# More product buffers, passthrough transposes ahead of W2, a shared activation table, and norms four groups ahead in a four-layer image kernel

## The chip, the cores and the metric

One core of a Trainium2 chip runs the whole program. The metric is the device time of one execution in microseconds (us), the median of several.

## What is computed

Two images of 64 x 64 tokens with 256 channels pass through four layers, all in float32:

```python
# layers 0 and 2, "triangle" (H = 8 heads of d_k = 32)
q, k, v1, v2 = x @ Wq, x @ Wk, x @ Wv1, x @ Wv2            # (B, N, N, H, d_k)
att = softmax(einsum('bilhd,bljhd->biljh', q, k) / sqrt(d_k), axis=2)
out = einsum('biljh,bilhd,bljhd->bijhd', att, v1, v2)
h   = layer_norm(x + out @ Wo, ln_agg_g, ln_agg_b)
x   = layer_norm(relu(h @ W1 + b1) @ W2 + b2 + h, ln_out_g, ln_out_b)
# layer 1, global attention over the 4096 tokens of an image
xn  = layer_norm(x, ln_gamma, ln_beta); x = xn + attention(xn) @ w_p + b_p
# layer 3, depthwise 3x3 convolution, centre tap zero, plus x
```

## The kernel before, in words

The program is written engine by engine. Each engine has its own list of instructions, in the order of the code; semaphores, counted in tables such as `after(n)`, tie them together. Nothing reorders them.

**The triangle layers.** For each image a score phase (16 groups of four rows) fills `scores` and `v2`. Then the pair loop takes two rows of tokens at a time, 32 pairs an image. One step n works on four pairs at once: it prepares pair n+1 (`prep`: exponentials, softmax, transposes of the probabilities, V1), makes the products of pair n (`units`), and takes pair n-1 through Wo, the first norm and W1 (`dense`) and pair n-2 through W2 and the second norm (`last`). The products of a pair are 16 units of 16 channels: `UNITS = "DDDPDPDPDPDDPDPD"` says that VectorE (DVE) makes ten and GpSimd (POOL) six. Each unit is a 128x1024 elementwise product of `v2` with the probabilities, written to `prod_d` or `prod_p` (two buffers each), which TensorE (PE) then contracts with the diagonal of V1 in 16 small matmuls (L573). A buffer is free when PE has finished the unit that was in it (`product_free`).

PE's order in a step is: units 0 and 1, Wo (L588), units 2 to 5, W2 (L599) with the residual h added by two float32 matmuls of `hT` with the identity `eye` (L602), units 6 to 8, the transposes of the next pair's input (L612), units 9 and 10, the transposes of its probabilities (L625), unit 11, V1 (L633), the transposes of the normed rows (L639), units 12 to 15, W1 (L649). The norms take their square root on ScalarE (ACT, L686) and the reciprocal and one Newton step on DVE (L800 to L810); `hn` and `on`, the two normed results, are scaled copies on ACT (L694, L706). The output is then multiplied by `out_g` and gets `out_b` on POOL (L843, L845), and the sync engine (SP) stores it (L531).

**The global layer.** Before the attention of an image, 8 groups of 512 tokens are normed. Per group: DVE takes moments (L1072, L1077), ACT a square root (L1174), DVE finishes the inverse (`inverse`, L1083 to L1092), ACT writes `centred` (L1185), POOL multiplies by gamma and adds beta (L1119, L1122), PE transposes (L1140) and makes Q (L1149) and V (L1156), ACT and DVE split K and V into high and low parts (L1171, L1100, L1191, L1108). The body for group g does all parts of the norm of group g+3.

**The convolution.** 16 groups of eight rows are loaded, transposed on PE (L1488), copied by ACT into a padded image and two flat copies (L1525 to L1529), summed on DVE (L1571) and finished on PE (L1501, L1504).

## Time and profile before

| what | value |
|---|---|
| time before, median of 3 runs | 4797.53 us (4789.62 to 4798.88) |
| profiled execution: time, span | 4795.72 us, 4793.9 us |
| PE, DVE, ACT, POOL busy over the span | 93%, 71%, 52%, 45% |
| mean granted PE clock | 0.969 |
| pair loops | 146 to 690, 831 to 1367, 3430 to 3974, 4113 to 4658 us |
| global layer | 1373 to about 3285 us |
| convolution | 4658 to 4794 us |

The shares are means over stages of different kinds: in the pair loops POOL is nearly always busy, and in the global attention nearly never. What a change is worth is read in the stage that it touches. "Busy" for PE is modelled from pipelined matmuls, so starts of rows are a better measure than durations: the time from one row's start to the next row's start is what the first one costs.

### The profile page before, as it was taken

How to read it: one execution, taken by the hardware profiler on the slowest of the kernel's cores; microseconds unless marked ns; L12 is line 12 of the kernel's file. 1: busy time of each engine (PE TensorE's matmuls, PEld its weight loads, DVE VectorE, ACT ScalarE, POOL GpSimd, SP SyncE). 2: the span in 40 equal slices, each digit the busy share in tenths (PEclk: the TensorE clock that was granted, in tenths of full speed). 3: DMA queues.
4: the chain of work that ended last, by engine and by line, in shares of the span. 5: the costliest groups of instructions: out<-in, count | busy, mean ns of one | idle time of the engine just before them, and what ended most of it. 6: DMA issues, size and time to landing. Idle time of an engine off the chain costs nothing. (4 is left out here: it accounts for less than half of the span.)

```text
span 4793.9 us, 211499 instructions
## 1 busy us (share of the span) xinstructions
PE 4481.8 (93%) x88368; PEld 3832.5 (80%) x88368; DVE 3391.9 (71%) x5582; ACT 2487.0 (52%) x6340; POOL 2179.2 (45%) x1192
## 2 busy tenths in 40 slices
PE   8899978999958999999789999998899997899979
PEld 7788867788857888888678888887788886788869
DVE  3799953899945666666656666664599982699968
ACT  4577744667734443434343443433467663577754
POOL 0799950999942000000210000000399990699960
PEclk9999989999979999999899999999999998999989
DMA  3000011000022000000210000002100003000013
GB/s 92 20 25 25 24 57 55 23 24 25 25 64 73 17 13 16 16 14 15 65 60 13 16 13 16 16 12 66 39 26 24 25 23 87 25 24 25 25 49 111
DMA packets 189079, 165.90 MB, mean 35 GB/s; under 512 B 26576, under 2 KB 183760, under 8 KB 188880
## 3 DMA queue, kind: packets, MB, share of 16 engines
q1 hardware_dynamic: 188880, 163.09, 11.2%
q8 instruction: 143, 2.34, 0.2%
q14 instruction: 56, 0.46, 0.0%
HBM read 112.69 MB, written 50.33 MB: 34 GB/s over the span
## 5 line engine op out<-in xcount | busy, mean ns | idle before, releaser
L830 POOL TENSOR_TENSOR tri_work<-tri_v,tri_work 128x1024 f32<-128x1024 f32 x768 | 1803.2, 2377 | 63.0 <-PE tri_psum L573 60.5
L749 DVE TENSOR_TENSOR tri_work<-tri_v,tri_psum 128x1024 f32<-128x1024 f32 x1280 | 1505.1, 1216 | 176.2 <-PE tri_psum L573 162.1
L573 PE MATMUL tri_psum<-tri_work 128*32 128x64 f32 x65536 | 1111.7, 221 | 39.9 <-issue 17.1
L573 PEld LDWEIGHTS tri_psum<-tri_work 128*32 128x32 f32 x65536 | 968.9, 110 | 199.8 <-DVE tri_work L749 73.1
L1320 ACT ACTIVATE global_work<-global_psum,global_work 128x512 f32<-128x512 f32 x512 | 351.6, 687 | 935.0 <-PE global_psum L1270 935.0
L1289 PE MATMUL global_psum<-global_v_parts,global_pT_high 128*128 128x512 f32 x2048 | 774.6, 414 | 8.1 <-DVE global_pT_low L1381 4.6
L1363 DVE TENSOR_REDUCE global_work<-global_work 128x1 f32<-128x512 f32 x512 | 349.5, 683 | 445.5 <-ACT global_work L1320 445.5
L1402 POOL TENSOR_TENSOR global_work<-global_work,global_bp 128x256 f32<-128x256 f32 x64 | 47.1, 736 | 1329.0 <-DVE global_work L1357 1329.0
L1292 PE MATMUL global_psum<-global_v_parts,global_pT_low 128*128 128x256 f32 x2048 | 574.7, 281 | 0.0
L1289 PEld LDWEIGHTS global_psum<-global_v_parts,global_pT_high 128*128 128x128 f32 x2048 | 385.8, 188 | 103.7 <-DVE global_pT_low L1381 23.2
L1270 PE MATMUL global_psum<-global_k_high,global_q_high 128*128 128x512 f32 x1024 | 421.6, 412 | 12.1 <-DVE global_q_low L1340 12.1
L1270 PE MATMUL global_psum<-global_k_high,global_q_low 128*128 128x512 f32 x1024 | 404.3, 395 | 0.0
L1270 PE MATMUL global_psum<-global_k_low,global_q_high 128*128 128x512 f32 x1024 | 403.6, 394 | 0.0
L1292 PEld LDWEIGHTS global_psum<-global_v_parts,global_pT_low 128*128 128x128 f32 x2048 | 388.7, 190 | 2.6
L1381 DVE TENSOR_TENSOR global_pT_low<-global_psum,global_pT_high 128x512 fp32r<-128x512 f32 x512 | 354.1, 692 | 17.6
L156 DVE CAST global_pT_high<-global_psum 128x512 fp32r<-128x512 f32 x512 | 349.9, 683 | 18.2 <-PE global_psum L1280 18.2
L1328 ACT ACTIVATE global_work<-global_work 128x1024 f32<-128x1024 f32 x256 | 291.4, 1141 | 47.0 <-DVE global_work L1369 47.0
L675 ACT ACTIVATE tri_psum<-tri_scores,tri_neg_max 128x64 f32 (+1 forms) x1024 | 306.9, 300 | 11.7 <-PEq L267 10.3
L1280 PE MATMUL global_psum<-eye,global_work 128*128 128x128 f32 x2048 | 307.4, 273 | 4.9 <-ACT global_work L1328 4.9
L837 POOL MEMSET tri_work<- 128x8192 f32 x4 | 27.7, 6926 | 624.8 <-POOLq L267 624.8
L1280 PEld LDWEIGHTS global_psum<-eye,global_work 128*128 128x128 f32 x2048 | 254.0, 141 | 67.0 <-ACT global_work L1328 5.8
L686 ACT ACT_TABLE_LOAD x120 | 154.0, 1283 | 260.1 <-DVE tri_psum L793 260.1
(160 smaller groups left out, 7091.1 us busy)
## 6 DMA issues: line engine op xcount, KB each, us to landing
tri_work<-in_x SPq DMA_DIRECT2D x192, 128.0 KB, 2.0
tri_work<-x SPq DMA_DIRECT2D x192, 128.0 KB, 2.0
x<-tri_work SPq DMA_DIRECT2D x128, 128.0 KB, 1.7
tri_work<-in_x SPq DMA_DIRECT2D x128, 64.0 KB, 2.2
global_work<-x SPq DMA_DIRECT2D x16, 512.0 KB, 4.3
xn<-global_work SPq DMA_DIRECT2D x16, 512.0 KB, 4.9
qT<-global_work SPq DMA_DIRECT2D x32, 256.0 KB, 2.2
global_work<-qT SPq DMA_DIRECT2D x64, 128.0 KB, 2.2
```

The costliest lines, as they stand in the source:

```text
L156: return lib.tensor_copy(to, of)
L573: mm = nc.tensor.matmul(psum[32 * g:32 * g + 32, OW, to:to + N], v1_diag[:, at_diag:at_diag + 32], src[:, at_ * N:at_ * N + N], start=(u = ...
L675: ins = nc.scalar.activation(psum[:, T, c * N:c * N + N], scores_i[:, r, bass.ds((i + 1) * 2 + ii, 1), :].rearrange("p a l -> p (a l)"), A ...
L749: nc.vector.tensor_tensor(prod_d[k % 2].rearrange("p (d j) -> p d j", d=CU), v2[:, c:c + CU, :], psum[:, A[n.slot], head * N:(head + 1) * ...
L830: nc.gpsimd.tensor_tensor(prod_p[k % 2].rearrange("p (d j) -> p d j", d=CU), v2[:, c:c + CU, :], a_sb[n.slot][:, h * N:(h + 1) * N].unsque ...
L1270: mm = nc.tensor.matmul(psum[:, SB[c % 2], :], q_part[:, nxt.slot, k, :], k_part[:, k, keys], start=(k == 0 and at_ == 0), stop=(k == KC - ...
L1280: mm = nc.tensor.transpose(psum[:, TB[c % 2], t * P:t * P + P], rows[n.slot][:, c * BANK + t * P:c * BANK + (t + 1) * P], eye)
L1289: nc.tensor.matmul(psum[:, O[n.slot], :], pT_high[:, c % PT_SLOTS, t * P:t * P + P], v_parts[:, kt, :], start=(kt == 0), stop=False, skip_ ...
L1292: mm = nc.tensor.matmul(psum[:, O[n.slot], 0:E], pT_low[:, c % PT_SLOTS, t * P:t * P + P], v_high[:, kt, :], start=False, stop=(kt == KT - ...
L1320: nc.scalar.activation(rows[nxt.slot][:, c * BANK:(c + 1) * BANK], psum[:, SB[c % 2], :], ACT.Identity, bias=row_shift[nxt.slot]).then_inc ...
L1363: nc.vector.tensor_reduce(maxima[:, c:c + 1], rows[nxt.slot][:, c * BANK:(c + 1) * BANK], AX_X, ALU.max).then_inc(s["chunk_max"], 1)
L1381: nc.vector.tensor_tensor(pT_low[:, c % PT_SLOTS, :], psum[:, TB[c % 2], :], pT_high[:, c % PT_SLOTS, :].bitcast(F32), ALU.subtract).then_ ...
```

## The change

It has five parts.

- Triangle layers: five buffers for DVE's products and three for POOL's, where there were two of each.
- Triangle layers, PE: the residual h enters the second norm's bank first, by two matmuls in transpose mode, and the four matmuls of W2 accumulate on it. The transposes of the next pair's input stand behind unit 10, directly ahead of those of the probabilities.
- Triangle layers, norms: ACT computes Ln and then Exp(-0.5 x) in place of a square root, and one table of activation functions that holds both is loaded once a pair loop. DVE's reciprocal goes. The chain on DVE has four instructions where it had five.
- Outputs: in layer 0 ACT writes the normed rows back to PSUM, DVE multiplies them by `out_g` between its units 8 and 9, and POOL still adds `out_b`. In layer 2 neither is done; the convolution's copies of the image apply weight and bias (Copy becomes Identity with a scale and a bias from memory), and two small loads fetch them.
- Global layer: the moments and the inverse are computed for group g+4, behind the low part of K; ACT's `centred` is written for group g+3 with what the step before left, directly behind the high part of K.

```diff
+D_BUFFERS, P_BUFFERS = 5, 3
...
-            nc.scalar.activation(root, var_of, ACT.Sqrt, bias=eps).then_inc(s["root"], 1)
+            nc.scalar.activation(log, var_of, ACT.Ln, bias=eps).then_inc(s["log"], 1)
+            act.wait_ge(s["log"], after_root(n, 1, 1))
+            nc.scalar.activation(near, log, ACT.Exp, scale=-0.5).then_inc(s["root"], 1)
...
-            act.wait_ge(s["out_stored"], after(old - 1, 16))
-            nc.scalar.activation(on, psum[:, X, 0:E], ACT.Identity, bias=shift[:, 1:2], scale=rstd[:, 1:2]
+            if not scaled:
+                act.wait_ge(s["out_stored"], after(old - 1, 16))
+            nc.scalar.activation(on_psum if scaled else on, psum[:, X, 0:E], ACT.Identity, ...
...
+                    nc.scalar.preload_act_table_set("natural_log_exp_and_others")
...
-            nc.vector.reciprocal(near, root).then_inc(s["rstd"], 1)
...
                         if units:
                             unit(n, 8)
+                        if last and scaled:
+                            dve.wait_ge(s["on_ready"], after(old))
+                            dve.wait_ge(s["out_stored"], after(old - 1, 16))
+                            nc.vector.tensor_tensor(on, on_psum, out_g[:, :], ALU.mult).then_inc(s["scaled"], 1)
+                        if units:
                             unit(n, 9)
...
-                        if last:
-                            pool.wait_ge(s["on_ready"], after(old))
-                            nc.gpsimd.tensor_tensor(on, on, out_g[:, :], ALU.mult).then_inc(s["scaled"], 1)
+                        if last and scaled:
                             pool.wait_ge(s["scaled"], after(old))
...
-            ins = nc.scalar.activation(img[:, k, lines, 1:N + 1], both[:, k], ACT.Copy)
+            ins = nc.scalar.activation(img[:, k, lines, 1:N + 1], both[:, k], ACT.Identity, bias=norm_b[:, k:k + 1], scale=norm_g[:, k:k + 1])
...
-        triangle_layer(nc, consts, x2, l2, x3, "tri2")
+        triangle_layer(nc, consts, x2, l2, x3, "tri2", False)
```

On PE, in the pair loop, this stands from W2 to the probabilities' transposes before (L573 is a unit, `tri_work` the products, `tri_w` W2; `eye` marks the residual, the input and the probabilities in this order):

```order
L599 MATMUL tri_psum<-tri_w,tri_work 128x256 x4
L602 MATMUL tri_psum<-eye,tri_work 128x128 x2
...
L573 MATMUL tri_psum<-tri_work 32x64 x16
L609 ISA
L612 MATMUL tri_psum<-eye,tri_work 128x128 x2
L561 REGISTER_ALU
L573 MATMUL tri_psum<-tri_work 32x64 x16
...
L625 MATMUL tri_psum<-eye,tri_work 128x2x64 x4
```

and this after the change (L575 is the unit, L601 the residual, L604 W2, L614 the input's and L623 the probabilities' transposes):

```order
L601 MATMUL tri_psum<-eye,tri_work 128x128 x2
L604 MATMUL tri_psum<-tri_w,tri_work 128x256 x4
...
L575 MATMUL tri_psum<-tri_work 32x64 x16
L611 ISA
L614 MATMUL tri_psum<-eye,tri_work 128x128 x2
...
L623 MATMUL tri_psum<-eye,tri_work 128x2x64 x4
```

The residual has moved ahead of W2, and no unit stands between the two groups of transposes.

On DVE, in layer 0's pair loop, the end of a step after the change (L808 and L810 are the last two of the norm's chain, L751 is a unit; before, the two units stood next to each other):

```order
L808 SCALAR_TENSOR_TENSOR tri_small<-tri_psum,tri_small 128x2
L809 REGISTER_ALU
L810 SCALAR_TENSOR_TENSOR tri_small<-tri_psum,tri_small 128x2
...
L751 TENSOR_TENSOR tri_work<-tri_v,tri_psum 128x1024
L815 ISA
L816 TENSOR_TENSOR tri_work<-tri_psum,tri_out_g 128x256
...
L751 TENSOR_TENSOR tri_work<-tri_v,tri_psum 128x1024
```

What is new is the wait (L815) for ACT's result, and the multiplication behind it.

On DVE, in the global layer's loop over groups, before (L1072 and L1077 are the moments of group g+3, L1100 the low part of K of group g+1, L1083 to L1092 the inverse of group g+3) and below it after (L1101 the low part of K, L1075 and L1080 the moments, L1086 to L1095 the inverse of group g+4):

```order
L1072 BN_STATS global_work<-global_work 128x6 x4
...
L1077 BN_AGGR global_work<-global_work 128x2 x4
...
L1100 TENSOR_TENSOR global_k_low<-global_psum,global_k_high 128x2x512
L1083 RECIPROCAL global_work<-global_work 128x4
L1084 ISA
L1085 SCALAR_TENSOR_TENSOR global_work<-global_work 128x4
```

```order
L1101 TENSOR_TENSOR global_k_low<-global_psum,global_k_high 128x2x512
L1072 ISA
L1073 ISA
L1075 BN_STATS global_work<-global_work 128x6 x4
...
L1080 BN_AGGR global_work<-global_work 128x2 x4
L1086 RECIPROCAL global_work<-global_work 128x4
L1087 ISA
L1088 SCALAR_TENSOR_TENSOR global_work<-global_work 128x4
```

The low part of K no longer stands behind the moments, which wait for a load.

## Rows read from the trace of the kernel before

**Rows 1.** Busy time of each engine in two stretches, with PE's granted clock.

```profile
core 0: us, PE busy (x) PEld busy (x) DVE busy (x) ACT busy (x) POOL busy (x), PEclk, DMA share, GB/s
187.00:640.00 453.00, 451.24 (x15900) 389.87 (x15903) 409.98 (x630) 319.01 (x1003) 440.70 (x228) 1.00 0.08 25
...
4658.00:4794.00 136.00, 119.51 (x1024) 118.02 (x1024) 108.62 (x169) 64.95 (x118) 0.00 (x0) 0.93 0.39 125
```

**Rows 2.** Waits from 200 to 640 us, PE's weight loads and DVE: total us, times, longest.

```profile
PEld tri_psum L573 <- DVE tri_work L749: 13.8, 55, 0.3
...
DVE tri_work L749 <- PE tri_psum L573: 32.5, 29, 1.4
```

**Rows 3.** POOL in time, one step: start us, us, row, idle before it.

```profile
393.32 4.71 POOL L830 TENSOR_TENSOR tri_work<-tri_v,tri_work 128x1024 f32<-128x1024 f32 x2
398.24 9.37 POOL L830 TENSOR_TENSOR tri_work<-tri_v,tri_work 128x1024 f32<-128x1024 f32 x4 [0.21 <-PE tri_psum L573]
407.57 0.73 POOL L843 TENSOR_TENSOR tri_work<-tri_work,tri_out_g 128x256 f32<-128x256 f32 x1
...
409.07 4.72 POOL L830 TENSOR_TENSOR tri_work<-tri_v,tri_work 128x1024 f32<-128x1024 f32 x2
```

**Rows 4.** PE in time, the pieces of a step that the change touches.

```profile
402.94 0.44 PE L612 MATMUL tri_psum<-eye,tri_work 128*128 128x128 f32 x2
403.31 1.10 PE L573 MATMUL tri_psum<-tri_work 128*32 128x64 f32 x64
404.34 0.66 PE L625 MATMUL tri_psum<-eye,tri_work 128*128 128x128 f32 x4
404.92 0.65 PE L573 MATMUL tri_psum<-tri_work 128*32 128x64 f32 x32
...
416.68 0.61 PE L602 MATMUL tri_psum<-eye,tri_work 128*128 128x128 f32 x4
417.22 0.99 PE L573 MATMUL tri_psum<-tri_work 128*32 128x64 f32 x56
```

**Rows 5.** DVE in time, the same step.

```profile
404.62 0.15 DVE L800 RECIPROCAL tri_small<-tri_small 128x2 f32<-128x2 f32 x1
...
405.41 0.16 DVE L810 SCALAR_TENSOR_TENSOR tri_small<-tri_psum,tri_small 128x2 f32<-128x2 f32 x1
405.51 4.80 DVE L749 TENSOR_TENSOR tri_work<-tri_v,tri_psum 128x1024 f32<-128x1024 f32 x4
411.41 2.35 DVE L749 TENSOR_TENSOR tri_work<-tri_v,tri_psum 128x1024 f32<-128x1024 f32 x2 [1.10 <-PE tri_psum L573]
413.68 0.43 DVE L767 TENSOR_TENSOR tri_psum<-tri_psum,tri_work 128x256 f32<-128x256 f32 x1
414.02 2.34 DVE L749 TENSOR_TENSOR tri_work<-tri_v,tri_psum 128x1024 f32<-128x1024 f32 x2
```

**Rows 6.** ACT in time, its two normed results in the same step.

```profile
405.61 0.56 ACT L694 ACTIVATE tri_work<-tri_psum,tri_small 128x256 f32<-128x256 f32 x1 [1.26 <-DVE tri_small L810]
...
406.63 0.56 ACT L706 ACTIVATE tri_work<-tri_psum,tri_small 128x256 f32<-128x256 f32 x1
```

**Rows 7.** POOL in time, the start and the end of image 0's pair loop.

```profile
160.16 14.06 POOL L830 TENSOR_TENSOR tri_work<-tri_v,tri_work 128x1024 f32<-128x1024 f32 x6 [1.49 <-PE tri_psum L573]
...
683.99 0.72 POOL L845 TENSOR_TENSOR tri_work<-tri_work,tri_out_b 128x256 f32<-128x256 f32 x1
```

**Rows 8.** POOL's first, fourth and last of eight gamma products, image 1.

```profile
2353.05 2.34 POOL L1119 TENSOR_TENSOR global_work<-global_work,global_gamma 128x1024 f32<-128x1024 f32 x1 [56.31 <-ACT global_work L1185]
...
2375.01 2.39 POOL L1119 TENSOR_TENSOR global_work<-global_work,global_gamma 128x1024 f32<-128x1024 f32 x1 [2.49 <-ACT global_work L1185]
...
2413.76 2.38 POOL L1119 TENSOR_TENSOR global_work<-global_work,global_gamma 128x1024 f32<-128x1024 f32 x1 [4.29 <-ACT global_work L1185]
```

**Rows 9.** DVE in time, two ops of the global inverse, POOL busy and POOL idle.

```profile
2355.64 2.19 DVE L1090 SCALAR_TENSOR_TENSOR global_work<-global_work 128x4 f32<-128x4 f32 x1
...
2391.49 0.16 DVE L1090 SCALAR_TENSOR_TENSOR global_work<-global_work 128x4 f32<-128x4 f32 x1
```

**Rows 10.** A plain copy of 128x256 on ACT: count, busy us, mean ns, idle before.

```profile
L690 ACT ACTIVATE tri_work<-tri_psum 128x256 f32<-128x256 f32 x128 | 48.2, 377 | 28.5 <-PE tri_psum L612 28.2
```

More of the change, by code:

```diff
@@ L201, in triangle_layer @@
         v1_diag = part(E * 32)
-        prod_d = [part(CU * N) for _ in range(2)]
-        prod_p = [part(CU * N) for _ in range(2)]
+        prod_d = [part(CU * N) for _ in range(D_BUFFERS)]
+        prod_p = [part(CU * N) for _ in range(P_BUFFERS)]
         a_sb = [part(HPOOL * N) for _ in range(2)]
@@ L212, in triangle_layer @@
         stats1, stats2 = small[:, 48:54], small[:, 54:60]
-        root, near, rstd, shift = (small[:, 60 + 2 * k:62 + 2 * k] for k in range(4))
+        log, near, rstd, shift = (small[:, 60 + 2 * k:62 + 2 * k] for k in range(4))
         eps = small[:, 70:71]
@@ L1039, in _ @@
                     half = b * (G // 2)
-                    for g in range(3):
+                    for g in range(4):
                         load(Step(half, g), g)
@@ L1092, in inverse, with body @@
                         nc.vector.scalar_tensor_tensor(shift, mean_of, -1.0, rstd, ALU.mult, ALU.mult).then_inc(s["rstd"], 1)
-                    def body(g, i, norms, ahead, now):
-                        if norms:
-                            moments(g + 3)
+                    def body(g, i, norms, centre, ahead, now):
                         if ahead:
@@ L1102, in body @@
                         if norms:
-                            inverse(g + 3)
+                            moments(g + 4)
+                            inverse(g + 4)
                         if now:
@@ L1133, in _, with body @@
                 def _(pe):
-                    def body(g, i, norms, ahead, now):
+                    def body(g, i, ahead, now):
                         if ahead:
@@ L1171, in body @@
                             nc.scalar.activation(k_high[:, :, keys], xT_psum(g + 1), ACT.Copy).then_inc(s["k_high"], 1)
-                        if norms:
-                            act.wait_ge(s["mean"], after(g + 3))
-                            nc.scalar.activation(root, mv.rearrange("p (t a) -> p a t", a=2)[:, 1], ACT.Sqrt, bias=eps).then_inc(s["root"], 1)
+                        if centre:
+                            act.wait_ge(s["rstd"], after(g + 3, 5))
+                            act.wait_ge(s["scaled"], after(g + 2))
+                            for t in range(T4):
+                                ins = nc.scalar.activation(centred[:, t, :], x_in[(g + 3).slot][:, t, :], ACT.Identity,
+                                                           bias=shift[:, t:t + 1], scale=rstd[:, t:t + 1])
+                            ins.then_inc(s["centred"], 1)
                         if now:
@@ L1181, in body @@
                         if norms:
-                            act.wait_ge(s["rstd"], after(g + 3, 5))
-                            act.wait_ge(s["scaled"], after(g + 2))
-                            for t in range(T4):
-                                ins = nc.scalar.activation(centred[:, t, :], x_in[(g + 3).slot][:, t, :], ACT.Identity,
-                                                           bias=shift[:, t:t + 1], scale=rstd[:, t:t + 1])
-                            ins.then_inc(s["centred"], 1)
+                            act.wait_ge(s["mean"], after(g + 4))
+                            nc.scalar.activation(root, mv.rearrange("p (t a) -> p a t", a=2)[:, 1], ACT.Sqrt, bias=eps).then_inc(s["root"], 1)
                         if now:
@@ L1429, in conv_layer @@
         tap = sb("tap", [P, KC, 9])
+        norm_g, norm_b = sb("weight", [P, KC]), sb("bias", [P, KC])
         diag = sb("diag", [P, KC, len(DIAG), P])
@@ L1468, in _ @@
                     sp.dma_start(tap[:, k, :], taps.rearrange("a b (k p) -> k p (a b)", p=P)[k], allow_slow_non_contiguous=True).then_inc(taps_in, 16)
+                for dst, src in ((norm_g, weight), (norm_b, bias)):
+                    sp.dma_start(dst[:, :], src.rearrange("(k p) -> p k", p=P), allow_slow_non_contiguous=True).then_inc(norm_in, 16)
                 for g in range(2, 6):
```

93 lines of the change are left out of this document (45 added, 48 removed).

## The prediction

> **What bounds the kernel now.** The change touches five stages, so I read busy time by stretch first, then the waits and single steps in time within each stretch.
>
> In the pair loops the first thing to see is that PE has nearly no idle time: 451.24 of 453 us, at a granted clock of 1.00 (2.4 GHz) [rows 1]. The four loops take 544, 536, 544 and 545 us, so they are 45% of the span, and what PE saves there is saved. The second thing is that POOL is just as full. It makes six products and the two output products back to back; one step lasts from 393.32 to 409.07, which is 15.75 us, with a single gap of 0.21 us [rows 3]. DVE is the one with slack: before its third unit it waits 1.10 us for PE to give a buffer back, once a step [rows 5], 32.5 us over 28 steps [rows 2]. So PE and POOL are both at their limit at 15.75 us a step, DVE follows at 14.65 us of its own, and to gain, PE and POOL must both get shorter, which is what the change's two halves do.
>
> In the global layer the norm sets the pace. POOL's gamma products start 7.3 us apart for the first groups (2353.05 to 2375.01, three intervals) and 9.7 us apart for the last four intervals (2375.01 to 2413.76) [rows 8]; POOL works 4.8 us of each. In the convolution PE is busy 119.51 of 136 us [rows 1].
>
> **The pair loop, PE.** Three terms, all on the path.
>
> The two residual matmuls took from 416.68 to 417.22, 0.54 us. A pair of 128x128 transposes in the same step took from 402.94 to 403.31, 0.37 us with the bubble behind it [rows 4]. Saved: 0.17 us. TensorE: Matmul & The Clock Gate, section Terms, in the Trainium skill says that float32 in transpose mode goes four times faster; by that the pair would take an estimated 0.14 us and save 0.40. No row here shows it so fast, and the sum goes by the row. Over 128 pairs that is 22 us by the row and 51 by the page.
>
> Two transposes cost 0.37 us and four cost 0.58 (404.34 to 404.92) [rows 4], so one more costs 0.105. Six in a row cost 0.79 instead of 0.95. Saved: 0.16 us. What waits for the moved pair is ACT's copy of it (L690), and V1 (L633) waits for that. The pair now ends about 1 us later, but V1 still has four transposes and a unit ahead of it, some 1.1 us, against a copy of 0.38 us [rows 10]: hidden, with little to spare.
>
> With five buffers DVE no longer has to wait until PE gives up unit 0 before it makes unit 2. PE's weight loads waited 13.8 us for DVE over 28 steps, 0.49 us a step [rows 2]. Part of that lies under matmuls still running, and part of it is only the bubble behind transposes. The bounds are 0 and 0.49; I take 0.20, nearer to the low end.
>
> PE's own step becomes 15.75 - 0.17 - 0.16 - 0.20 = 15.22 us, with bounds 14.93 and 15.42.
>
> **The pair loop, layer 2.** POOL loses both output products, 1.50 us (407.57 to 409.07), and with a third buffer the gap of 0.21: 14.04 us. DVE loses the reciprocal, 0.2 us from its start to the next op: about 14.45 plus waits. Both are below 15.22, so PE sets the step. The saving is 0.53 us for 2 x 32 pairs, **34 us** (21 to 52).
>
> **The pair loop, layer 0.** POOL keeps one product: 14.04 + 0.75 = 14.8 us. DVE gets one. A product of this shape with one operand in PSUM costs 0.34 us from its start to the next (413.68 to 414.02) [rows 5]. It also waits for ACT's result. ACT starts `hn` 0.20 us after DVE's last norm op starts (405.41, 405.61) and finishes the second result at 406.63 + 0.56 = 407.19 [rows 5, 6], 1.78 us after that op's start. DVE has only unit 8 to do meanwhile, about 1.3 us. So DVE stands about 0.5 us in each step, and unit 9, units 0 to 3 of the next pair and everything else on DVE are queued behind that wait; PE's last unit of the pair needs unit 9. DVE's step: 14.65 - 0.2 + 0.34 + 0.5 = 15.3 us, and the 0.1 us that PE and DVE lose to each other, now that both are close to the limit, makes 15.4 (an estimate). That is above PE's 15.22, so in layer 0 DVE becomes the bound. The saving is 0.35 us for 64 pairs, **22 us**. Bounds: 0 if DVE needs 15.75 again; 0.65 x 64 = 41 if the wait costs nothing.
>
> **ACT.** The two table loads a step and the square root go, Ln and Exp of two elements come. ACT waited for DVE and PE before and after, so nothing is added for it. In the loop the result arrives long before DVE asks for it.
>
> **Starts and ends of the four loops.** At the start PE waits for POOL, and POOL stood 1.49 us for a buffer [rows 7]; the third buffer takes that away: 4 x 1.5 = 6 us. At the end the store followed POOL's two products (the last starts at 683.99 and takes 0.72 [rows 7]): layer 2 loses both, 1.5 us for each image, and layer 0 exchanges one of 0.75 for one of 0.4. With the residual's 0.17 in two last steps of each loop: 6 + 3 + 0.7 + 1.4, **11 us** (4 to 16). The new table load at a loop's start takes the place of time in which ACT waits for PE, so I put it at nothing; uncovered it would cost the length of one load, four times, which the low bound holds.
>
> **The global layer.** In the last groups before, the low part of K stood behind the moments, and the moments behind a load. Now the moments have a whole step more for the load. The step is then bounded by the ring POOL, last op of the inverse, `centred`, POOL, which is what the first groups show: 7.3 us. There DVE's small ops with POOL busy took 2.19 us where they take 0.16 with POOL idle [rows 9], as they end only when POOL's product does. With the denser schedule this comes back in each step. I take 7.6 us a step: (9.7 - 7.6) x 4 intervals x 2 images = **17 us** (0 to 20).
>
> **The convolution.** An ACT copy of 128x256 takes 377 ns, and with a scale and a bias from memory 560 ns [rows 6, 10]: 0.18 us more. Before DVE's first sum eight such copies stand in a row, so the start gets 8 x 0.18 = **1.5 us later**. In the steady part ACT has six such copies a group, 1.1 us, which lie under PE. The two weight loads are issued ahead of ACT's first copy and arrive about when it starts; late, they cost under 1 us.
>
> **Sum.** 34 + 22 + 11 + 17 - 1.5 = 82.5 us. The profiled execution took 4795.72 us and the median is 4797.53, so 4795.7 - 82.5 = 4713.2 and, with the 1.8 us between them, **4715 us**.
>
> **The rivals.**
>
> *DVE's new wait eats layer 0's gain, or POOL's lock eats the global layer's.* For the first speaks that DVE had only 1.10 us of slack and gets 0.34 of work, a wait, and a place in PE's path; against it that five buffers let it run ahead. Price 22 us: 4737. For the second speaks that two such blocked ops a step add 2 x (2.19 - 0.16) = 4.1 us to DVE's step [rows 9], more than the 2.1 us that the new order is to save; against it that the first groups have such ops and run at 7.3 [rows 8]. Price 17 us: 4732. Both: 4754. In SBUF: State Buffer, section Who interferes with whom, the Trainium skill says that a DVE instruction with two SBUF inputs is blocked for a whole GpSimd instruction that reads SBUF. By that the small ops of the inverse stand behind POOL in each step, as this rival has it. By that rule, the trace agrees [rows 9]. Chance that one or both hold mostly: 0.22, for 4737 to 4760.
>
> *PE loses its waits altogether.* If the 0.49 us go and DVE hides the wait in layer 0, the steps are 14.93 and 15.1: 52 + 41 + 11 + 17 - 1.5 = 119.5 us less, 4678. For it: the whole 0.49 us is put down to DVE in the rows of waits [rows 2]. Against it: part of such a wait lies under matmuls still running. Chance 0.20, for 4664 to 4692.
>
> *Slower than before: the granted clock.* In the loop it was 1.00 with PE busy without a break; in the convolution, with PE busy 88% of the time, it was 0.93 [rows 1]. If DVE now paces PE in layer 0, and PE has gaps and six transposes together, the clock could fall to 1.2 GHz for a part of each step. A step of 15.22 us grows by 0.15 us for each 1% of mean clock, 19 us over 128 pairs. The gain of 82.5 is gone when the mean in the loops is below about 0.957, and at 0.94 the time is 4830. Against it: the gaps would be 0.2 us in 15.4. Chance 0.03.
>
> *The change does nothing that counts*, because POOL or DVE still holds PE at 15.75 for another reason (a chain from the exponentials to `a_copy` that the buffers don't shorten). Then only the ends and the global layer change: within 0.2% of before, or just faster. Chance 0.05, 0.03 of it within 0.2%.
>
> **How the numbers follow.** The forecast has 0.50, for 4692 to 4737. The range holds it and most of the two neighbours: 4682 to 4758. About 0.2% (10 us) is what a measurement of this kernel can tell from no change. Faster by more: 0.94; within: 0.03; slower: 0.03.
>
> **What would show it.** In the changed profile: PE's residual pair at 0.37 us and ahead of W2; six transposes in one piece of about 0.8 us; steps, read from one start of Wo to the next, of 15.2 us in layer 2 and 15.4 in layer 0; in layer 0 a wait of about 0.5 us on DVE for ACT ahead of the new product, none of 1.1 us before unit 2, and POOL idle about 0.6 us a step; gamma products 7.3 to 7.9 us apart in all groups; no table load inside the pair loops; DVE's first sum in the convolution 1.5 us later after the first load. I am wrong if the steps in layer 0 stay at 15.75, if PE waits at the transposes of the normed rows because `hn` comes late, or if the clock in the loops is below 0.98.

## The result, and the profile after

The changed kernel takes 4772.39 us, median of 5 runs (4766.53 to 4776.37), beside 4797.53 us (4789.62 to 4799.12) for the kernel before: a ratio of 0.9948, 95% interval 0.9934 to 0.9963. The forecast was 4715 us, with a range of 4682 to 4758. So the sign was right, 25 us came instead of 82.5, and the time is outside the range.

Where the time went, from the first instruction of each stage to that of the next (profiled executions, 4793.9 and 4770.4 us of span):

| stage | before | after | measured | forecast |
|---|---|---|---|---|
| layer 0 | 1373.3 | 1380.8 | +7.5 | about -28 |
| global layer | 1916.6 | 1910.6 | -6.0 | -17 |
| layer 2 | 1368.2 | 1341.1 | -27.1 | about -39 |
| convolution | 135.8 | 138.0 | +2.1 | +1.5 |

Layer 0, in which I saw 22 us and some 6 at starts and ends, has become slower. Busy time by stretch of the kernel after, to be held against [rows 1]; the second row is a stretch of layer 2:

```profile
core 0: us, PE busy (x) PEld busy (x) DVE busy (x) ACT busy (x) POOL busy (x), PEclk, DMA share, GB/s
187.00:640.00 453.00, 439.04 (x15676) 374.64 (x15668) 412.02 (x620) 250.74 (x969) 416.28 (x199) 1.00 0.08 25
3460.00:3900.00 440.00, 435.44 (x15764) 375.60 (x15768) 403.32 (x599) 251.53 (x962) 402.02 (x172) 1.00 0.08 26
```

In layer 0 PE now has 14 us of idle time in 453, where it had 2; in layer 2 it is nearly full. The granted clock is 1.00 (2.4 GHz) in both loops, as before, so it explains nothing. The waits of layer 0 after (200 to 640 us; total, times, longest), the answer to [rows 2]:

```profile
POOL tri_work L848 <- DVE tri_work L816: 35.2, 28, 2.9
PEld tri_psum L575 <- DVE tri_work L751: 30.4, 82, 0.9
...
DVE tri_work L816 <- ACT tri_psum L707: 16.1, 28, 0.6
DVE tri_psum L769 <- PE tri_psum L590: 13.6, 28, 1.1
PE tri_psum L575 <- DVE tri_work L751: 10.8, 28, 0.7
```

No engine is full, and there are waits in both directions: PE for DVE's products, DVE for PE's Wo (L590). That is the mark of a ring: a chain of work that leads from one engine through others back to the same instruction a step later, so that its length is the step. The steps, one start of Wo to the next, are 15.84 and 16.01 us by turns in layer 0 (mean 15.92) and 15.34 or 15.35 in layer 2; they were 15.76 in both. Only 27 of the 31 intervals of a loop have this length; the first two and the last two lie between 14.6 and 18.5 us before and after.

DVE in time, one step of layer 0 after, against [rows 5] (start, us, row, idle before it):

```profile
401.19 0.43 DVE L769 TENSOR_TENSOR tri_psum<-tri_psum,tri_work 128x256 f32<-128x256 f32 x1 [0.46 <-PE tri_psum L590]
401.53 2.34 DVE L751 TENSOR_TENSOR tri_work<-tri_v,tri_psum 128x1024 f32<-128x1024 f32 x2
...
405.72 2.35 DVE L751 TENSOR_TENSOR tri_work<-tri_v,tri_psum 128x1024 f32<-128x1024 f32 x2
...
408.58 0.16 DVE L810 SCALAR_TENSOR_TENSOR tri_small<-tri_psum,tri_small 128x2 f32<-128x2 f32 x1
408.68 1.22 DVE L751 TENSOR_TENSOR tri_work<-tri_v,tri_psum 128x1024 f32<-128x1024 f32 x1
410.48 0.42 DVE L816 TENSOR_TENSOR tri_work<-tri_psum,tri_out_g 128x256 f32<-128x256 f32 x1 [0.58 <-ACT tri_psum L707]
410.82 5.74 DVE L751 TENSOR_TENSOR tri_work<-tri_v,tri_psum 128x1024 f32<-128x1024 f32 x5
417.03 0.43 DVE L769 TENSOR_TENSOR tri_psum<-tri_psum,tri_work 128x256 f32<-128x256 f32 x1 [0.47 <-PE tri_psum L590]
```

PE in the same step, against [rows 4]:

```profile
402.85 0.44 PE L601 MATMUL tri_psum<-eye,tri_work 128*128 128x128 f32 x2
403.12 1.89 PE L604 MATMUL tri_psum<-tri_w,tri_work 128*128 128x256 f32 x8
404.94 2.71 PE L575 MATMUL tri_psum<-tri_work 128*32 128x64 f32 x160
407.58 0.44 PE L614 MATMUL tri_psum<-eye,tri_work 128*128 128x128 f32 x2
407.86 0.60 PE L623 MATMUL tri_psum<-eye,tri_work 128*128 128x128 f32 x4
408.39 0.65 PE L575 MATMUL tri_psum<-tri_work 128*32 128x64 f32 x32
...
412.08 0.65 PE L575 MATMUL tri_psum<-tri_work 128*32 128x64 f32 x32 [0.29 <-DVE tri_work L751]
412.67 2.05 PE L647 MATMUL tri_psum<-tri_work,tri_w 128*128 128x128 f32 x16
414.65 1.10 PE L575 MATMUL tri_psum<-tri_work 128*32 128x64 f32 x64
415.68 1.13 PE L590 MATMUL tri_psum<-tri_wo,tri_work 128*128 128x256 f32 x4
```

Read together they show the ring that I had missed. DVE's residual sum (401.19) waits for Wo. From it DVE works through units 4 to 7, softmax and moments, the norm's operations, unit 8, the wait for ACT, the output product and unit 9, which is done when PE starts the pair's last unit at 412.08. PE takes that unit, W1, two units of the next pair and Wo, and only then can the next residual sum start, at 417.03. 10.89 us on DVE and 4.95 on PE are 15.84 us, one of the two alternating steps. PE and DVE have the same period, and nothing that either does elsewhere shortens it. (Units 8 and 9 are DVE's own count; on PE the pair's units are counted over both makers.)

POOL in the same step, against [rows 3]:

```profile
395.16 0.73 POOL L848 TENSOR_TENSOR tri_work<-tri_work,tri_out_b 128x256 f32<-128x256 f32 x1 [1.26 <-DVE tri_work L816]
395.85 14.05 POOL L835 TENSOR_TENSOR tri_work<-tri_v,tri_work 128x1024 f32<-128x1024 f32 x6
410.98 0.73 POOL L848 TENSOR_TENSOR tri_work<-tri_work,tri_out_b 128x256 f32<-128x256 f32 x1 [1.08 <-DVE tri_work L816]
```

It no longer bounds anything: six products in 14.05 us, and a wait for DVE's product.

### The profile page after: what moved, and what is told of

It is laid out like the page before. It is cut to its first block and busy times, and to the rows that moved or that the text cites. A ratio compares the mean times of both kernels' runs of the same rounds, so it can differ in the third digit from the quotient of the medians.

```text
span 4770.4 us, 210527 instructions
## 1 busy us (share of the span) xinstructions
PE 4422.0 (93%) x88112; PEld 3769.6 (79%) x88112; DVE 3418.4 (72%) x5514; ACT 2237.7 (47%) x6240; POOL 2043.9 (43%) x1000
## 5 line engine op out<-in xcount | busy, mean ns | idle before, releaser
L751 DVE TENSOR_TENSOR tri_work<-tri_v,tri_psum 128x1024 f32<-128x1024 f32 x1280 | 1486.3, 1215 | 15.2 <-ACT tri_psum L701 15.1
L575 PE MATMUL tri_psum<-tri_work 128*32 128x64 f32 x65536 | 1103.1, 221 | 75.6 <-issue 36.8
L575 PEld LDWEIGHTS tri_psum<-tri_work 128*32 128x32 f32 x65536 | 965.5, 110 | 254.6 <-issue 149.2
L157 DVE CAST global_pT_high<-global_psum 128x512 fp32r<-128x512 f32 x512 | 350.1, 684 | 18.5 <-PE global_psum L1282 18.5
L673 ACT ACTIVATE tri_psum<-tri_scores,tri_neg_max 128x64 f32 (+1 forms) x1024 | 326.2, 319 | 0.0
L647 PE MATMUL tri_psum<-tri_work,tri_w 128*128 128x128 f32 x2048 | 268.5, 285 | 5.0 <-ACT tri_work L713 3.6
```

Of the source, the lines that this page charges most:

```text
L157: return lib.tensor_copy(to, of)
L575: mm = nc.tensor.matmul(psum[32 * g:32 * g + 32, OW, to:to + N], v1_diag[:, at_diag:at_diag + 32], src[:, at_ * N:at_ * N + N], start=(u = ...
L673: ins = nc.scalar.activation(psum[:, T, c * N:c * N + N], scores_i[:, r, bass.ds((i + 1) * 2 + ii, 1), :].rearrange("p a l -> p (a l)"), A ...
L751: nc.vector.tensor_tensor(prod_d[k % D_BUFFERS].rearrange("p (d j) -> p d j", d=CU), v2[:, c:c + CU, :], psum[:, A[n.slot], head * N:(head ...
```

## The experiments

Fifteen kernels, each in 5 rounds beside the kernel before, which took 4798.1, 4798.6, 4799.75 and 4799.86 us in the four groups. Steps are means over the steady intervals of one profiled execution, in us, without the first two and the last two of a loop.

| kernel | us | ratio to before (95%) | step, layer 0 | step, layer 2 |
|---|---|---|---|---|
| after | 4772.39 | 0.9948 (0.9934 to 0.9963) | 15.92 | 15.34 |
| e1 product behind unit 9 | 4738.16 | 0.9872 (0.9857 to 0.9887) | 15.34 | 15.34 |
| e2 layer 0's product on POOL | 4752.2 | 0.9903 (0.9888 to 0.9918) | 15.5 | 15.34 |
| e3 product ahead of unit 8 | 4839.14 | 1.0081 (1.0067 to 1.0095) | 17.05 | 15.34 |
| e4 = e1, 2 and 2 buffers | 4798.97 | 1.0000 (0.9991 to 1.0009) | 15.86 | 15.87 |
| e9 = e1, 2 and 3 | 4801.36 | 1.0006 (0.9997 to 1.0014) | 15.87 | 15.87 |
| e10 = e1, 5 and 2 | 4788.12 | 0.9971 (0.9959 to 0.9983) | 15.75 | 15.75 |
| e5 = e1, residual as before | 4777.25 | 0.9956 (0.9943 to 0.9969) | 15.61 | 15.61 |
| e6 = e1, pair as before | 4741.44 | 0.9875 (0.9861 to 0.9889) | 15.35 | 15.35 |
| e7 = e1, square root | 4779.48 | 0.9955 (0.9940 to 0.9970) | 15.68 | 15.73 |
| e14 = e6 and e7 together | 4756.85 | 0.9907 (0.9892 to 0.9922) | 15.56 | 15.52 |
| e15 = e6 and e4 together | 4781.52 | 0.9963 (0.9949 to 0.9976) | 15.75 | 15.76 |
| e12 before with 5 and 3 | 4779.64 | 0.9956 (0.9943 to 0.9969) | 15.61 | 15.61 |
| e8 = e1, global as before | 4743.77 | 0.9890 (0.9875 to 0.9904) | 15.34 | 15.34 |
| e11 = e1, norm loads first | 4737.51 | 0.9871 (0.9857 to 0.9886) | 15.34 | 15.34 |
| e13 = e11, `centred` late | 4743.35 | 0.9886 (0.9871 to 0.9901) | 15.34 | 15.34 |

**Is it the ring?** e1, in DVE's stream:

```diff
                         if units:
                             unit(n, 8)
+                            unit(n, 9)
                         if last and scaled:
                             ...tensor_tensor(on, on_psum, out_g...)
-                        if units:
-                            unit(n, 9)
```

> The changed kernel, with layer 0's output product on DVE moved from between units 8 and 9 to behind unit 9. In the changed kernel a layer 0 step takes 15.92 us. Ring theory: the step is held by a ring, residual sum on DVE, units 4 to 8, wait for ACT, product, unit 9 (10.84 us), then PE's last unit, W1, units 0 and 1, Wo (about 5.1 us), then the residual sum again. Moving the product and its wait (0.34 + 0.58 us) out of the ring leaves 15.0 us, below PE's own 15.35, so a layer 0 step takes 15.35 us and the kernel about 4772 - 64 x 0.57 = 4736 us. Load theory (DVE has simply too much to do in a step): only the wait of 0.58 us can go, the step stays above 15.5 and the kernel above 4750 us.

Measured 4738.16 us: the ring theory's number. The same work and the same product on the same engine, one place later, are worth 34 us. The global layer's first gamma product comes 32 us earlier (1381.3 instead of 1413.5), so nearly all of it is layer 0's, whose step falls to 15.34, the step of layer 2. What sets 15.34 is shown with e6 below. The waits of e1 in the same stretch:

```profile
PEld tri_psum L575 <- DVE tri_work L751: 12.3, 42, 0.3
...
DVE tri_work L817 <- ACT tri_psum L707: 0.4, 1, 0.4
```

The wait for ACT is gone, as unit 9 covers it, and PE waits less for DVE.

e2 puts that product back on POOL and has ACT write `on` in SBUF for layer 0 too.

> The changed kernel, with layer 0's output product back on POOL as before the change (ACT writes the normed rows to SBUF, POOL multiplies and adds). Ring theory: the ring loses the same 0.9 us, but POOL then has 6 products of 2.34 us and both output products, 14.04 + 1.50 = 15.54 us, so a layer 0 step takes 15.55 us and the kernel about 4749 us. Load theory: DVE is relieved of everything, the step falls to 15.35 or below and this kernel is faster than the one with the product behind unit 9.

Measured 4752.2 us, as the ring theory said; taking the product off DVE is no better than moving it, so DVE's load isn't the cause. The first four steady steps of each loop of layer 0 even take 15.33 or 15.34 us, e1's step, and only then does POOL, with its 15.54 us of work, hold them at 15.5. e3 is the dose in the other direction, the product ahead of unit 8.

> The changed kernel, with layer 0's output product moved the other way, ahead of unit 8, so that DVE's wait for ACT has nothing to hide it. Ring theory: the wait grows by what unit 8 hid, about 1.15 us, all of it in the ring: a layer 0 step takes about 17.05 us and the kernel about 4772 + 64 x 1.15 = 4846 us. Load theory: DVE's own work is the same, and what is lost in the wait is partly made up by shorter waits for Wo (0.49 us a step now): 16.5 us a step, 4812 us.

Measured 4839.14 us, 7 from the ring theory and 27 from the other. With nothing between the norm and the product, DVE waits for ACT all of that time, in each step (the waits of e3, 200 to 640 us):

```profile
DVE tri_work L814 <- ACT tri_psum L707: 43.4, 25, 1.7
PE tri_psum L575 <- DVE tri_work L751: 31.6, 25, 1.4
```

1.74 us instead of 0.58 a step, 1.16 more, and the step grew by 17.05 - 15.92 = 1.13: a wait on DVE ahead of unit 9 comes out in full.

**What the buffers are worth.** e4 is e1 with `D_BUFFERS, P_BUFFERS = 2, 2`.

> The kernel with the product behind unit 9, and two product buffers each for DVE and POOL, as before the change. If the buffers give what the prediction put them at, 0.2 us a step and 6 us at the starts of the loops, this kernel is 128 x 0.2 + 6 = 32 us slower than the one with five and three. If the waits before were only the slack of DVE against a busy PE, it is less than 10 us slower.

Measured 61 us slower than e1, twice what was expected, and level with the kernel before. Whose buffers?

```diff
-D_BUFFERS, P_BUFFERS = 5, 3
+D_BUFFERS, P_BUFFERS = 2, 3    # e9;  5, 2 for e10
```

> The kernel with layer 0's output product behind DVE's unit 9 (4738 us), with 2 buffers for DVE's products and 3 for POOL's. Base for the comparison: 5 and 3 buffers 4738 us, 2 and 2 buffers 4799 us, so 61 us or 0.45 us a step hang on the buffers, where the prediction had 0.20 us and put it on DVE's. Theory POOL: in the 2 and 2 kernel PE's weight loads waited for POOL's products (11.5 us in 27 steps) and hardly for DVE's, and POOL stood 1.7 us a step for a buffer, so it is POOL's third buffer that pays: 4738 to 4750 us here, steps of 15.34 to 15.45 us. Theory DVE (the prediction's): DVE waits 1.1 us a step for PE to give up unit 0 and is late with unit 2: 4775 to 4799 us, steps of 15.7 to 15.85 us.

> The same kernel with 5 buffers for DVE's products and 2 for POOL's. Theory POOL: 4785 to 4799 us, steps of 15.75 to 15.87 us, with POOL waiting about 1.7 us once a step for PE and PE's loads waiting for POOL. Theory DVE: 4738 to 4755 us, steps of 15.35 to 15.5 us. If each set of buffers is worth about half, both kernels come out near 4768 us.

Both theories fell, and so did their sum. Either small set alone takes nearly all: 63 and 50 us. (e10's nine runs lie between 4771.9 and 4792.09, wider than any other's; its profiled one is the shortest.) The waits say why. e9, with two for DVE (200 to 640 us):

```profile
DVE tri_work L751 <- PE tri_psum L575: 34.5, 28, 4.6
PEld tri_psum L575 <- DVE tri_work L751: 25.8, 55, 0.6
```

and e10, with two for POOL:

```profile
POOL tri_work L834 <- PE tri_psum L575: 27.2, 28, 2.0
PEld tri_psum L575 <- POOL tri_work L834: 15.8, 28, 0.6
```

Each is a ring of its own, maker to PE and back through the buffer, and the step is the longest ring, not a sum over them.

**The parts of PE's work, undone one at a time.** e5 puts the residual's two plain matmuls back behind W2; e6 moves the pair's two transposes back ahead of PE's units 9 and 10.

> The kernel with layer 0's output product behind DVE's unit 9 (4738 us), but with the residual behind W2 as two plain matmuls against the identity. Theory row: the pair of transposes takes 0.27 us from its start to W2's in the changed kernel and the two matmuls took 0.54, and PE bounds both layers now, so 0.27 x 128 = 35 us: 4773 us, steps of 15.6 us. Theory that the ring through DVE still bounds layer 0: the two matmuls lie in that ring as well, so the same there; the price could be as low as the prediction's 0.17 x 128 = 22 us, 4760 us, if the bubble behind the transposes is only moved.

> The kernel with layer 0's output product behind DVE's unit 9 (4738 us), but with the pair's two transposes back ahead of units 9 and 10, away from the four others. Theory of the prediction: two bubbles instead of one cost PE 0.16 us a step, 128 x 0.16 = 20 us: 4758 us, steps of 15.50 us. Theory that the move gains nothing in the whole, because five units in a row ask more of the products: 4738 us, steps of 15.34 us.

e5: 39 us slower and a step of 15.61, 0.27 more, in both layers: the row was right (402.85 to 403.12 above), the prediction's 0.17 too small.

e6: 3 us, and a step of 15.35, the same to 0.01. Merging the transposes, priced at 20 us, is worth nothing that the runs can show. But it does shorten PE's work. With the pair apart, PE goes from unit 6 to the end of the six transposes in 3.47 us (e6, layer 2):

```profile
3604.76 1.55 PE L575 MATMUL tri_psum<-tri_work 128*32 128x64 f32 x96
3606.24 0.44 PE L614 MATMUL tri_psum<-eye,tri_work 128*128 128x128 f32 x2
...
3608.23 0.65 PE L575 MATMUL tri_psum<-tri_work 128*32 128x64 f32 x32
```

With the five units in a row, the same work takes 3.46 us in e1 (3615.29 to 3618.75), and in it PE waits for DVE. DVE's product for PE's unit 10, the start of that unit, and the wait of PE's weight loads from 3460 to 3890 us:

```profile
3616.08 1.22 DVE L751 TENSOR_TENSOR tri_work<-tri_v,tri_psum 128x1024 f32<-128x1024 f32 x1
```

```profile
3617.36 0.65 PE L575 MATMUL tri_psum<-tri_work 128*32 128x64 f32 x32
```

```profile
PEld tri_psum L575 <- DVE tri_work L751: 6.6, 28, 0.2
```

The product ends at 3617.30, and the unit starts 0.71 us after the one before it, where the two units ahead of that took 0.45 each: 0.26 us lost, in each of the 28 steps. e6 has no such wait in this stretch. So the merge saves PE about 0.27 us (the transposes are shorter, and so are the units that now stand together), and PE gives it back waiting for unit 10. Wo starts at 3610.20 and DVE's residual sum at 3611.53; from there over its units 4 and 5, softmax and moments to the end of that product DVE has no idle time; then come PE's unit 10 and the rest of its step up to the next Wo (3625.55). This is a second ring, 15.35 us long, and it sets the 15.34 of layer 2. PE's own work in e1 is shorter by the wait, some 15.08 us (an estimate, 15.34 - 0.26). In e5, DVE's moments wait 0.25 us for the later residual, so the 0.27 lies on this path too.

**ACT's table loads**, which I had put at nothing:

```diff
-   nc.scalar.activation(log, var_of, ACT.Ln, bias=eps)
-   nc.scalar.activation(near, log, ACT.Exp, scale=-0.5)
+   nc.scalar.activation(log, var_of, ACT.Sqrt, bias=eps)
...
+   nc.vector.reciprocal(near, log)      # VectorE
```

> The kernel with layer 0's output product behind DVE's unit 9 (4738 us), but with the square root and the reciprocal in the place of Ln and Exp, so that ACT loads a table twice a step again (2.57 us) and DVE has 0.2 us more. Theory that ACT's loads lie in its waits (it waits 3.2 and 1.7 us a step for DVE and PE): within 0.1 us a step, 4735 to 4748 us. Theory that they are on the path now that PE is shorter: a step longer by up to 1.3 us for the load ahead of the root; above 4760 us.

Measured 41 us slower than e1: both theories missed, the first in kind, the second in size. ACT, DVE and PE of e7 in a step of layer 2:

```profile
3602.14 1.28 ACT L673 ACT_TABLE_LOAD   x1
3603.44 0.32 ACT L673 ACTIVATE tri_psum<-tri_scores,tri_neg_max 128x64 f32 x1
...
3608.26 1.28 ACT L684 ACT_TABLE_LOAD   x1 [2.05 <-DVE tri_psum L792]
```

```profile
3606.24 0.20 DVE L772 RECIPROCAL tri_small<-tri_small 128x8 f32<-128x8 f32 x1 [0.33 <-ACT tri_psum L673]
```

```profile
3609.37 0.65 PE L575 MATMUL tri_psum<-tri_work 128*32 128x64 f32 x32 [0.39 <-DVE tri_work L748]
```

ACT loads twice a step. The load ahead of the root (3608.26) comes behind ACT's wait for DVE and costs nothing here: DVE makes two products meanwhile and goes on with the norm at 3610.36 without a wait. The load ahead of the exponentials (3602.14) is on the path. The exponentials end at 3606.21, DVE's softmax waits 0.33 us for them, which it doesn't in e1, and the product behind the moments starts at 3608.09. It is the one for PE's unit 10, and PE stands 0.39 us for it in this step and 0.55 in the next. From PE's unit 10 over W1, the relu, the load, the exponentials, softmax and moments back to unit 10 is a third ring, and it holds the step at 15.65 and 15.82 us by turns. e7 also brings DVE's reciprocal back (0.2 us), but it stands behind that product, and DVE still waits 0.66 us for Wo in this step. A load costs 1.30 us here, from its start to the next activation. The Trainium skill (ScalarE: Activation LUTs, section What ACT_TABLE_LOAD costs) has 1.283 us for the load, which agrees, and a drain of 1.38 us with it, of which these rows show nothing: the relu ahead of the load ends at 3602.12.

**Do the merged transposes make the rest needed?** e14 and e15 undo two parts at once.

> Two undone together: the pair's two transposes back ahead of PE's units 9 and 10 (alone 4741 us, steps 15.35) and the square root back with its two table loads (alone 4779 us, steps 15.73). Theory that five units in a row are what makes the late norm cost, since PE comes to DVE's product behind the norm's operations one place earlier: much less than the 38 us, steps of 15.35 to 15.5 us, 4741 to 4760 us. Rival, a ring through ACT's table load ahead of the exponentials that does not contain the order of the units: 15.7 us steps, 4775 to 4782 us.

> Two undone together: the pair's two transposes back ahead of units 9 and 10 (alone 4741 us) and 2 and 2 buffers (alone 4799 us, steps 15.86). Theory that five units in a row are what needs the buffers: steps of 15.45 to 15.6 us, 4755 to 4770 us. Rival, that two buffers cost the same in either order: 15.8 us and more, 4795 us.

With the pair where it was, the square root costs 15 us instead of 41, and 2 and 2 buffers 40 instead of 61. So part of both prices belongs to the five units in a row, in which PE comes to unit 10, DVE's product behind the moments, without the pair's transposes ahead of it. The rest doesn't: e14's steps in layer 2 are 15.43 and 15.61 by turns, and e15's are 15.76. That last one is the kernel before's step, though PE has 0.27 us less to do: with two buffers each it is the buffers that set 15.76, and PE's shorter residual gains nothing. The time of e14 is the one of its first theory, with steps just above it; that of e15 lies between its two theories, so neither held.

**The buffers alone.** e12 is the kernel before with 5 and 3 buffers.

> The kernel before with one part of the change alone, 5 and 3 buffers for the products of DVE and POOL instead of 2 and 2. In the kernel before POOL needed 15.54 us a step beside its gap of 0.21 us, and PE 15.75. Theory of the prediction (PE gets 0.20 us back, POOL bounds it at 15.54): steps of 15.55 us, 108 x 0.2 = 22 us: 4775 us. Theory that PE's own work is 15.34 us with the new order, + 0.27 for the residual by matmuls, + 0.16 for the second bubble = 15.77: the buffers alone give nothing, 4793 to 4800 us, and the 61 us of the two buffer experiments are what the new order needs, not what it gains over before.

Measured 4779.64 us, 20 less, steps of 15.61: the first theory by its time. In PE's rows of a step no unit starts late any more (three in a row take 1.48 us and two 1.03, in e12 as in e6), so the limit is PE's own work with the old residual and the pair apart, 15.61, and not POOL's 15.54. In e6 that own work is 15.35; the difference is the residual's 0.27. ACT still loads two tables a step in this kernel, so at 15.61 and with the pair apart the loads are hidden.

**The global layer.** e8 is e1 with the norms three groups ahead in the old order.

> The kernel with layer 0's output product behind DVE's unit 9 (4738 us), but with the global layer's norms three groups ahead in the old order. Theory of the trace (gamma products 7.3 to 8.7 us apart instead of up to 9.7, but one more group paced by PE behind the last of them): the new order is worth 6 us in the whole layer, so 4742 to 4746 us; first to last gamma 61 us instead of 54, last gamma to last low part of V 18.6 us instead of 21.8. Theory of the prediction (17 us, and something else in after's layer lost 10 of them): 4755 us. Theory that the layer gains nothing: 4738 us.

Measured 5.6 us slower, as the trace had it. POOL's gamma products of after, image 1, the fourth to the last but for their second products, against [rows 8]:

```profile
2377.51 2.37 POOL L1121 TENSOR_TENSOR global_work<-global_work,global_gamma 128x1024 f32<-128x1024 f32 x1 [2.57 <-ACT global_work L1178]
...
2385.83 2.38 POOL L1121 TENSOR_TENSOR global_work<-global_work,global_gamma 128x1024 f32<-128x1024 f32 x1 [3.48 <-DMA xn<-global_work]
...
2393.49 2.40 POOL L1121 TENSOR_TENSOR global_work<-global_work,global_gamma 128x1024 f32<-128x1024 f32 x1 [2.80 <-DMA xn<-global_work]
...
2402.15 2.38 POOL L1121 TENSOR_TENSOR global_work<-global_work,global_gamma 128x1024 f32<-128x1024 f32 x1 [3.77 <-DMA xn<-global_work]
...
2409.57 2.39 POOL L1121 TENSOR_TENSOR global_work<-global_work,global_gamma 128x1024 f32<-128x1024 f32 x1 [2.56 <-ACT global_work L1178]
```

The last four intervals take 32.1 us instead of 38.8, so 6.7 us for each image. What ends POOL's wait in three of them is no longer ACT but the store of the normed rows, which has to leave its buffer. And the end gives 3.2 us back: the last low part of V starts 21.8 us after the last gamma product and not 18.6.

```profile
2432.36 1.22 DVE L1108 TENSOR_TENSOR global_v_parts<-global_psum,global_v_parts 128x1024 fp32r<-128x1024 f32 x1 [4.40 <-ACT global_v_parts L1191]
```

```profile
2431.40 1.23 DVE L1110 TENSOR_TENSOR global_v_parts<-global_psum,global_v_parts 128x1024 fp32r<-128x1024 f32 x1 [4.40 <-ACT global_v_parts L1193]
```

(Before and after.) Four low parts of V are left behind the last gamma product in both kernels. The first of them starts 1.0 us after it before and 3.2 us after, and the second follows 6.5 us later instead of 5.5: this fits gamma products that have run ahead of the rest of a group's work, so that only part of their lead is a gain. What paces that rest was not tested. e13 tried to get the 3 us back by moving `centred` behind the copies of Q in ACT's step.

> The kernel with layer 0's output product behind DVE's unit 9 and the convolution's norm loads first (4737.5 us), with the four `centred` operations of the global layer moved back behind the copies of Q, where they stood in the kernel before, in the same step. Theory that it is this place that makes the tail longer (last gamma to last low part of V 21.8 us, 18.6 before): 3 us less for each image, 4731 us. Rival, that the ring POOL, inverse, `centred`, POOL then waits for ACT's copies of Q in every step: gamma intervals of 8.5 us and more instead of 7.7, 4740 to 4750 us.

Measured 4743.35 us, 6 us slower than e11: the rival held in the time. The place of `centred` did set the tail, which is 19.0 us instead of 21.8, but two of image 1's intervals are now 10.8 us, with 6 us of waiting for ACT, and that costs more.

**The convolution.** e11 issues the two norm loads ahead of the taps.

> The kernel with layer 0's output product behind DVE's unit 9 (4738 us), with the convolution's weight and bias of the norm loaded ahead of the taps. Theory that ACT's first copy waited for these loads (their issue took 2.8 us and stood behind 2.0 us of the taps'): the copy starts some 1.5 to 2 us earlier and the convolution takes 136 us instead of 138: 4736 us. Rival, that the taps, now later, are what counts: 138 us still, 4738 us.

The weight's load and ACT's first copy in after:

```profile
4635.44 2.30 SPq L1474 DMA_DIRECT2D conv_weight<-in_L_conv_ln_out_g  x1
...
4639.98 1.45 ACT L1531 ACTIVATE conv_image<-conv_psum,conv_bias,conv_weight 128x512 f32<-128x512 f32 x2 [11.26 <-DMA conv_bias<-in_L_conv_ln_out_b]
```

From the stage's first load to DVE's first sum: 10.99 us before, 13.10 after, 11.96 in e11. But e11's stage is 137.7 us long against 138.0 in after and 138.4 in e1, which has after's convolution. Of the 1.1 us at the start, no more is left at the end than two executions differ by; DVE's longest wait for PE there is 2.7 us instead of 1.9. Its time equals e1's, as the rival had it.

e1 and e11 are the fastest versions here, 60 and 62 us below the kernel before of their groups.

## Why the prediction was wrong, step by step

**Layer 0's step of 15.4, the step that failed.** I added up DVE's own work (14.65 - 0.2 + 0.34 + 0.5), put 0.1 for what PE and DVE lose to each other, and took the largest engine. The terms of DVE's work held: the product takes 0.34 us (410.48 to 410.82), the wait for ACT is 0.58. What stood at 0.1 was the 0.46 us in which DVE waits for Wo, and it is not a loss beside the bound but part of the ring that is the bound. I counted DVE as free of PE once its buffers were deep, but Wo comes behind W1, and W1 behind the unit that DVE makes last. The sentence that unit 9 and the rest "are queued behind that wait; PE's last unit of the pair needs unit 9" named this path, and I didn't follow it round. The product's place cost 0.58 us a step against what the others gave: 15.92 - 15.34. Over 54 steady steps that is 31 us, and e1 shows 34. The rival "DVE's new wait eats layer 0's gain" was the right one and was priced at zero gain, where the gain turned into a loss; with 0.22 it had less than it deserved, given that its own text names a place in PE's path.

**The merged transposes, 0.16 us: 0.00** (e6). The six do take 0.81 us (407.58 to 408.39), as forecast, and PE's work is even 0.27 us shorter. But the sum took PE's work for the step. PE now comes to unit 10 before DVE has made it and waits 0.26 us. I had asked only whether ACT's copy of the moved pair would come too late, not what the units would ask for that now come earlier.

**The residual, 0.17: 0.27** (e5), between my row and the estimate by the page, 0.40. The two plain matmuls took 0.54, the two transposes 0.27; half, not a quarter.

**DVE's buffer wait, 0.20: 0.15** (e12). Near in size by luck, since its bounds were 0 and 0.49. The prediction had PE and POOL both at their limit at 15.75. Neither was: before the change the buffer rings set the step at 15.76, with PE's own work at 15.61 (e12) and POOL's at 15.54 right below; so the three PE terms were never a sum. With the buffers as they were, the residual gains nothing (e15, 15.76), and with more buffers alone PE's work holds the step at 15.61; only with both changed does it fall to 15.34. The saving of 0.42 a step was forecast as 0.53.

**ACT, "nothing is added": 0.39 us a step** that would have been lost (e7). The loads were hidden at 15.76, and at 15.61 too (e12). In the changed order they would set the step at 15.73, and with the pair apart at 15.52 instead of 15.35 (e14 against e6).

**How many steps.** I multiplied by 32 pairs a loop; the new length holds for 27 intervals. Layer 2: 54 x 0.42 = 22.7 us instead of 34.

**Starts and ends, 11 us.** The ends of layer 2 came out better: from ACT's last `hn` to the next stage's first load 19.43 us before (4638.63 to 4658.06) and 15.33 after (4617.12 to 4632.45), 4.1 us for the second image instead of 1.7, and 1.3 us for the first. Layer 0's did not: 1.4 us longer for the first image, 0.1 for the second. The starts gave nothing. POOL's wait of 1.49 us for a buffer [rows 7] is gone, and it makes nine products in one piece. PE still stands several times in this stretch; the profile names no releaser, and that it waits for these products is not shown:

```profile
4109.43 21.02 POOL L835 TENSOR_TENSOR tri_work<-tri_v,tri_work 128x1024 f32<-128x1024 f32 x9 [0.59 <-ACT tri_psum L701]
```

In that loop the first two steps took 35.4 us and had taken 34.2, the last two 33.4 and 32.5; these are single executions, and the same two first steps take 34.4 us in e1.

**The global layer, 17: 6.** The intervals are 8.0 us in the mean of the last four, not 7.6, which makes 13 us of 17, and the tail takes 6 back. DVE's blocked operation came in each step as forecast, [rows 9]; it takes about 2.2 us and ends when POOL's product does (2382.37 for the first below). By SBUF — State Buffer, section Who interferes with whom, in the Trainium skill, a DVE instruction with two SBUF inputs contends with a GpSimd instruction that reads SBUF. The trace agrees:

```profile
2380.23 2.14 DVE L1093 SCALAR_TENSOR_TENSOR global_work<-global_work 128x4 f32<-128x4 f32 x1
...
2388.46 2.24 DVE L1093 SCALAR_TENSOR_TENSOR global_work<-global_work 128x4 f32<-128x4 f32 x1
```

**The convolution, 1.5: 2.1.** 1.5 for the copies, as the rows had it, and 0.6 for the load, that I had put under 1.

What stays open: why the merged row of transposes costs POOL's and DVE's buffer rings more than the old order at 2 and 2 buffers (15.86 against 15.76) was argued from the order on PE and not measured by itself. And that PE's own work in the changed order is some 15.08 us is an estimate; no run here reached it. In layer 0 of e1 PE waits for unit 10 in every second step only, and what holds the others at 15.34 was not followed.

## What to carry to other kernels

When several engines are within a few per cent of each other, don't stop at the fullest one: follow each instruction that one engine waits for round to itself, add up that ring, and take the longest; an operation that may wait belongs behind the last thing that another engine needs, as its place alone was worth 34 us here. Savings in such a loop don't add up; the step is the longest of several limits: ask for each what would be the limit without it, and price a hidden cost by the period after the change. Work that is moved away brings the next work forward, and that may then wait for another engine, as PE's unit 10 does here. And count the steps at the new length from the trace, not from the loop's trips.

## What the runs showed that I had not expected

Two float32 transposes of 128x128 ahead of an accumulation take 0.27 us where two matmuls against the identity behind it took 0.54. Taking either maker's buffers away costs as much as taking both (63, 50 and 61 us). A 128x512 copy on ACT with scale and bias from memory took 787 ns in the convolution instead of 617. And the issue of a transposed weight load of 128x2 took 2.30 us of SP's queue behind the taps and 0.50 us ahead of them (e11), while the load behind it took 0.47 in both: the time went with the place in the queue, and not with the load.
